# A cross-attention and expert kernel on one core: the prologue in a new order, with contiguous loads and key and query slots filled by DMA

**Trace summary.** One profiled execution on the slowest core, in us unless ns is written; L12 is line 12 of the kernel. 1 busy time (PEld: TensorE's weight loads), 2 busy tenths in 40 slices (PEclk: granted clock), 3 DMA queues, 4 the chain that ended last, 5 costly groups with the idle time before them and its releaser, 6 DMA issues.

```text
span 385.0 us, 7131 instructions
## 1 busy us (share of the span) xinstructions
PE 365.8 (95%) x2732; PEld 228.0 (59%) x2732; DVE 300.1 (78%) x459; ACT 211.4 (55%) x375; POOL 126.2 (33%) x170
## 2 busy tenths in 40 slices
PE   5958999999999999999999999999999799999996
PEld 2756575333333333333733453489899688999985
DVE  6896978799999999999499317076699966787875
ACT  5637533698999899989478857621122231412211
POOL 5040553103043333323233222000277574016800
PEclk9999999699999999999999969999999999999999
DMA  7965880016060514234100200020032213003301
GB/s 240 376 224 204 267 316 5 2 40 189 5 224 4 186 43 143 86 106 125 60 3 3 60 3 3 2 57 2 2 109 85 82 59 107 0 3 93 127 0 54
DMA packets 23465, 35.56 MB, mean 92 GB/s; under 512 B 5620, under 2 KB 17268, under 8 KB 21876
## 3 DMA queue, kind: packets, MB, share of 16 engines
q1 hardware_dynamic: 23432, 35.12, 28.3%
HBM read 27.15 MB, written 7.34 MB: 90 GB/s over the span
## 4 chain that ended last, share of the span: by engine, by line
PE 79%; DVE 12%; issue 3%; ACT 3%; POOL 1%; POOLq 0%; ACTq 0%; DVEq 0%
PE psum L1059 38%; PE psum L1205 17%; PE psum L1129 13%; PE psum L1136 7%; DVE negm L956 5%; PE psum L1147 2%; DVE x_sb L942 2%; ACT PB L716 1%; DVE nt L823 1%; PE psum L1218 1%; DVE KS L924 1%; ACT TMP L761 1%; DVE xn L827 1%; PE psum L1188 1%; PE psum L1071 1%
## 5 line engine op out<-in xcount | busy, mean ns | idle before, releaser
L956 DVE TENSOR_REDUCE negm<-psum 128x1 f32<-128x1024 f32 x128 | 154.1, 1223 | 12.2 <-PE psum L1136 11.6
L716 ACT ACTIVATE PB<-psum 128x512 f32<-128x512 f32 x256 | 138.0, 599 | 34.6 <-PE psum L1129 26.8
L1129 PE MATMUL psum<-QS,KS 64*128 64x512 f32 x256 | 93.3, 466 | 1.1 <-DVE rows L858 0.6
L1136 PE MATMUL psum<-KS,QS 64*128 64x512 f32 x276 | 89.1, 454 | 1.9 <-DVE negm L956 1.6
L1205 PE MATMUL psum<-PB,VA 128*17 128x256 f32 x1024 | 82.3, 396 | 2.1 <-ACT TMP L761 2.1
L731 ACT ACTIVATE PB<-psum 128x512 f32<-128x512 f32 x40 | 22.1, 597 | 98.6 <-PE psum L1059 98.6
L1129 PEld LDWEIGHTS psum<-QS,KS 64*128 64x128 f32 x256 | 38.6, 189 | 52.3 <-ACT PB L716 40.5
L628 POOL TENSOR_SCALAR R<-RAW 128x512 fp32r<-128x512 f32 x32 | 21.5, 670 | 99.7 <-PE psum L1059 75.7
L1059 PE MATMUL psum<-XT,R 128*128 128x512 f32 x192 | 46.7, 392 | 0.0
L1205 PEld LDWEIGHTS psum<-PB,VA 128*17 128x17 f32 x1024 | 17.5, 96 | 46.7 <-issue 35.7
L631 POOL TENSOR_TENSOR R<-RAW,R 128x512 fp32r<-128x512 f32 x32 | 43.2, 1349 | 2.7
(11 more groups left out here) (139 smaller groups left out, 373.4 us busy)
## 6 DMA issues: line engine op xcount, KB each, us to landing
RAW<-in_ew_dram SPq DMA_DIRECT2D x32, 256.0 KB, 2.7
KS<-ks_d SPq DMA_DIRECT2D x24, 256.0 KB
QS<-qs_d SPq DMA_DIRECT2D x48, 128.0 KB
ks_d<-SWH SPq DMA_DIRECT2D x8, 512.0 KB, 4.0
qs_d<-SWH SPq DMA_DIRECT2D x4, 512.0 KB, 5.0
RAW<-in_sw_dram SPq DMA_DIRECT2D x6, 256.0 KB, 2.7
x_sb<-in_x_dram SPq DMA_DIRECT2D x2, 512.0 KB, 6.0
PB<-in_ctxT_dram SPq DMA_DIRECT2D x2, 512.0 KB, 7.2
```

The costliest lines, as they stand in the source:

```text
L716: act.activation(PB[:, n % PR, i * N:(i + 1) * N], bank[t % 3], ACT.Exp, scale=DK ** -0.5).then_inc(exp_done, 1)
L956: dve.tensor_reduce(negm[:, g % 2, r // QT, r % QT:r % QT + 1], psum[:, k0:k0 + 2, :].rearrange("p a n -> p (a n)"), AX.X, ALU.max, negate ...
L1129: pe.matmul(bank[t % 3], KS[s][rows, j, kp * P:(kp + 1) * P], QS[s][rows, j, :], start=True, stop=True).then_inc(scores_done, 1)
L1136: return pe.matmul(ring_bank(("max", m), half), QS[s][rows, j, qt * P:(qt + 1) * P], KS[s][rows, j, :], start=True, stop=True)
```

**Old kernel.**

| | us |
|---|---|
| median of three runs | 385.39 (384.61 to 388.20) |
| profiled execution | 386.84 |
| its span, first to last instruction | 385.0 |
| TensorE busy | 365.8 (95%) |
| VectorE busy | 300.1 (78%) |
| ScalarE busy | 211.4 (55%) |
| GpSimd busy | 126.2 (33%) |

**Task.**

```
x = x + attention(layernorm(x), ctx, ctx)        # 16 heads of 16, softmax over 1024 keys
x = x + ffn(layernorm(x))                        # shared SwiGLU of width 512
                                                 # + 8 experts of width 256, the best two gated per token
attention: softmax((n Wq' + bq)(ctx Wk' + bk)' / 4) (ctx Wv' + bv) Wo' + bo
```

**Modification.**

- **Loads.** The host lays out the context by halves of 512 tokens and the weights so that each partition's data is one piece; x is read as four consecutive tokens per partition, and the output written so. The new order of the queue: key weights, context half 0, x of batch 0, the small constants, context half 1, query weights, value weights, x of batch 1, the context of batch 1. Output weights and bias rows move behind stack 1.
- **Jobs.** K of both head halves over context half 0 come before the turn of batch 0. The turn of batch 1 and the last V job of batch 0 come after the first maximum, the others are dealt out beside the maxima by a table. The B job is gone; the value bias is added to the attention's result of each group, by GpSimd in one more instruction in groups 0 to 5, by VectorE within its two instructions in groups 6 and 7.
- **Slots.** Slot 0 is filled as before; the bias rows of slots 1 and 2 are copied from slot 0 by two DMAs per stack, ahead of the nine loads. `load_bias(0)`, which writes into slot 0, waits for stacks 1 and 2.
- **GpSimd** splits off the low part of batch 1's context, after batch 1 is normalised; the output weights' split comes after the negated maxima.
- **Maxima** are done once.

```diff
-    jobs = [("T", 0, 0, 0), ("T", 0, 1, 0)]
-    for m in range(2):
-        jobs += [("K", 0, m, 0), ("K", 0, m, 1), ("Q", 0, m, 0)]
+    jobs = [("K", 0, 0, 0), ("K", 0, 1, 0), ("T", 0, 0, 0), ("T", 0, 1, 0), ("K", 0, 0, 1), ("Q", 0, 0, 0)]
+    jobs += [("K", 0, 1, 1), ("Q", 0, 1, 0)]
     jobs += [("V", 0, i, 0) for i in range(4)] + [("T", 1, 0, 0), ("T", 1, 1, 0)]
...
-    jobs += [("V", 1, i, 0) for i in range(4)] + [("B", 0, 0, 0)]
+    jobs += [("V", 1, i, 0) for i in range(4)]
...
+    steps = [("split", 0), ("split", 1), ("stats", 0), ("rstd", 0), ("split", 2), ("norm1", 0), ("split", 3)]
+    steps += [("job", 0), ("mid", 0), ("job", 1), ("job", 2), ("job", 3), ("mid", 2), ("mid", 3), ("mid", 1)]
+    steps += [("job", 4), ("mid", 4), ("job", 5), ("mid", 5), ("split", 4), ("job", 6), ("mid", 6)]
+    steps += [("stats", 1), ("rstd", 1), ("job", 7), ("mid", 7), ("norm1", 1), ("job", 8), ("job", 9)]
+    steps += [("split", 5), ("split", 6), ("job", 10)]
+    beside_max = {0: [11], 2: [12, 13], 4: [14], 6: [15], 8: [16], 10: [17], 12: [18], 13: [19],
+                  15: [20], 17: [21], 19: [22], 21: [23]}
     for m in range(LEAD):
         steps.append(("max", m))
-        if m % 2 and n < NJ:
-            steps.append(("job", n))
-            n += 1
-        if m == UG - 3:
-            steps.append(("wo",))
+        steps += [("job", n) for n in beside_max.get(m, [])]
+        if m == 3:
+            steps += [("mid", 12), ("mid", 13)]
...
+            xt = x.rearrange("(b p t) d -> p b t d", b=B, p=P)
+            sp.dma_start(wraw[:, WK], wkT).then_inc(ld_w[WK], 16)
+            sp.dma_start(PB[:, 0, :], ctxT[0]).then_inc(ld_ctx[0], 16)
+            sp.dma_start(x_sb[:, 0:4, :], xt[:, 0]).then_inc(ld_x[0], 16)
             sp.dma_start(small[:, :], smalls).then_inc(ld_small, 16)
+            sp.dma_start(PB[:, 1, :], ctxT[1]).then_inc(ld_ctx[1], 16)
+            sp.dma_start(wraw[:, WQ], wqT).then_inc(ld_w[WQ], 16)
+            sp.dma_start(wraw[:, WV], wvT).then_inc(ld_w[WV], 16)
+            sp.dma_start(x_sb[:, 4:8, :], xt[:, 1]).then_inc(ld_x[1], 16)
+            sp.dma_start(PB[:, 2:4, :], ctxT[2:4].rearrange("c p n -> p c n")).then_inc(ld_ctx[2], 16)
...
                 if g < SLOTS:
-                    sp.wait_ge(ks_init, g + 1)
-                    sp.wait_ge(qs_init[g], 1)
+                    sp.wait_ge(ks_init, 1)
+                    sp.wait_ge(qs_init, 1)
+                    if g:
+                        for stk in (KS, QS):
+                            sp.dma_start(raw(stk[s][BIAS_ROW::RSTEP, :, :]), raw(stk[0][BIAS_ROW::RSTEP, :, :]))\
+                                .then_inc(stk_loaded[s], 16)
...
                     sp.wait_ge(*freed(("negmax", g)))
+                    for s in range(1, SLOTS):
+                        sp.wait_ge(stk_loaded[s], stack_count(s))
...
-                if c == 2:
+                if c == 3:
                     load_stack(0)
                 if c == 5:
                     load_stack(1)
+                    sp.dma_start(woraw, woP).then_inc(ld_wo, 16)
+                    sp.dma_start(rows[:, :], bias_rows.rearrange("(a n) -> a n", a=1).broadcast_to([P, D + NE]))\
+                        .then_inc(ld_rows, 16)
                     load_stack(2)
...
-                elif st[0] == "zero":
-                    pool.memset(raw(QS[st[1]][:, :, :]), 0.0).then_inc(qs_init[st[1]], 1)
...
+                elif st[0] == "split" and splits[st[1]][:2] == ("c", 1):
+                    if st[1] == 5:
+                        pool.wait_ge(xn_ready, 8)
+                    pool.wait_ge(split_hi, st[1] + 1)
+                    c = 2 + splits[st[1]][2]
+                    pool.tensor_tensor(R1[:, 4 + c, :], PB[:, c, :], raw(R1[:, c, :]), ALU.subtract)\
+                        .then_inc(ctx_lo[1], 1)
...
-                    pool.tensor_tensor(RC, U[g % 2], RC, ALU.mult).then_inc(rc_ready, 1)
+                    pool.tensor_tensor(RC, U[g % 2], RC, ALU.mult).then_inc(rc_scaled, 1)
+                    pool.wait_ge(rc_scaled, g - 1)
+                    hg = (g - 2) % HG
+                    pool.tensor_scalar(RC, RC, bv_sb[:, hg:hg + 1], None, ALU.add).then_inc(rc_ready, 1)
...
                 elif n == 0:
-                    act.wait_ge(pool_split, 2)
                     act.wait_ge(w_lo, 3)
-                    act.wait_ge(ctx_lo, 4)
+                    act.wait_ge(ctx_lo[0], 2)
+                    act.wait_ge(ctx_lo[1], 2)
+                elif n == 6:
+                    act.wait_ge(pool_split, 1)
...
-                    for _ in range(1 if m < UG - 4 else 2):
-
-                        maxima(m, 1)
-                        last = maxima(m, 0)
-                    last.then_inc(ring_full, 1)
+                    maxima(m, 1)
+                    maxima(m, 0).then_inc(ring_full, 1)
```

More of the change, by code:

```diff
@@ L135, in around_unit @@
         return todo
[L138 to L142, removed]
-        steps.append(("job", n))
[L144 to L147, removed]
+    steps = [("split", 0), ("split", 1), ("stats", 0), ("rstd", 0), ("split", 2), ("norm1", 0), ("split", 3)]
[5 more added lines that the diff above has]
+                  15: [20], 17: [21], 19: [22], 21: [23]}
     for m in range(LEAD):
         steps.append(("max", m))
-        if m % 2 and n < NJ:
-            steps.append(("job", n))
-            n += 1
-        if m == UG - 3:
-            steps.append(("wo",))
+        steps += [("job", n) for n in beside_max.get(m, [])]
+        if m == 3:
+            steps += [("mid", 12), ("mid", 13)]
         if m == UG + 1:
             steps.append(("negmax", 0))
-    steps += [("job", i) for i in range(n, NJ)] + [("mid", NJ - 1), ("clear",)]
+    steps.append(("clear",))
     for n in range(NU + 6):
@@ L338, in xattn_ffn @@
         ks_init = sem("ks_init")
-        qs_init = [sem(f"qs_init{i}") for i in range(SLOTS)]
+        qs_init = sem("qs_init")
         acc_zero = sem("acc_zero")
@@ L346, in xattn_ffn @@
         w_lo = sem("w_lo")
-        ctx_lo = sem("ctx_lo")
+        ctx_lo = [sem(f"ctx_lo{b}") for b in range(B)]
         pool_split = sem("pool_split")
+        rw_split = sem("rw_split")
         pool_chain = sem("pool_chain")
@@ L525, in _ @@
                 load_chunk(c)
[L526 removed]
+            ot = out.rearrange("(b p t) d -> p b t d", b=B, p=P)
             sp.wait_ge(*freed(("y", NE)))
[L528 removed]
+            sp.dma_start(ot[:, 0], x_sb[:, 0:4, :]).then_inc(stored, 16)
             sp.wait_ge(half_final, 1)
[L530 removed]
+            sp.dma_start(ot[:, 1, 0:2, :], x_sb[:, 4:6, :]).then_inc(stored, 16)
             sp.wait_ge(*freed(("y", LAST_Y)))
[L532 removed]
+            sp.dma_start(ot[:, 1, 2:4, :], x_sb[:, 6:8, :]).then_inc(stored, 16)
             sp.wait_ge(stored, 48)
@@ L972, in _ @@
                     dve.memset(acc, 0.0).then_inc(acc_zero, 1)
-                elif st[0] == "split":
+                elif st[0] == "split" and splits[st[1]][:2] != ("c", 1):
                     split_low(st[1])
@@ L1005, in _ @@
                     dve.wait_ge(*freed(("sums", g)))
-                    dve.tensor_copy(ao[g % HG][0], RC).then_inc(a_hi, 1)
+                    bias = bv_sb[:, g % HG:g % HG + 1]
+                    dve.tensor_scalar(ao[g % HG][0], RC, bias, None, ALU.add).then_inc(a_hi, 1)
                     dve.wait_ge(a_hi, g + 1)
-                    dve.tensor_tensor(ao[g % HG][1], RC, raw(ao[g % HG][0]), ALU.subtract).then_inc(a_lo, 1)
+                    dve.scalar_tensor_tensor(out=ao[g % HG][1], in0=RC, scalar=bias, in1=raw(ao[g % HG][0]),
+                                             op0=ALU.add, op1=ALU.subtract).then_inc(a_lo, 1)
                 elif st[0] == "xpose2":
@@ L1066, in job @@
                     pe.wait_ge(job_free[n % 4], n // 4)
-                if kind == "B":
-                    pe.wait_ge(ld_small, 16)
-                    pe.wait_ge(ld_wo, 16)
-                    for hg in range(HG):
-                        r = pe.matmul(o[:, 0:D], bv_sb[:, hg:hg + 1].broadcast_to([P, P]), woraw[:, hg, :],
-                                      start=(hg == 0), stop=(hg == HG - 1))
-                elif kind == "T":
+                if kind == "T":
                     pe.wait_ge(xn_ready, 4 * b + 4)
```

95 lines of the change are left out of this document (36 added, 59 removed).

**Estimate beforehand.** Bound: GpSimd's zeroing delays VectorE in the prologue, TensorE stops 4.03 us, its clock falls. Terms -2.0 (stack 0), +1.5 (clock fall), -0.4 (stretch), -0.1 make -1.0 us, from 385.39 to 384.4; range 380.3 to 387.4.

**Effect.** The changed kernel took 383.62 us in the median of 20 runs (379.87 to 386.92), the kernel before 385.29 in 20 runs beside it (383.01 to 389.39): 1.67 us less, 0.43% of the medians. The forecast was 384.4, one microsecond less than before. The profiled execution of after took 385.92, its span 384.1, against 386.84 and 385.0.

What follows compares the result with a forecast made beforehand.

Steps and rivals of the forecast that it cites:

- Part 1: Load order: batch 0's x, now third transfer, lands at 6.5 us; a landing up to 7.9 costs nothing more.
- Part 2: Normalising batch 0: GpSimd's power waits for VectorE's context subtraction, ending 12.05 instead of 10.95; normalised at 14.25, was 10.0.
- Part 3: Two K projections fit before the turn, but their evictions queue on VectorE; first query part stored 3.5 us later, at 20.9.
- Part 4: Storing and loading stack 0: it stands at about 30.3, first maximum before at 32.27; gain 2.0 us, from 2.8 to -0.1.
- late end of 32.4: Slow bound for stack 0's arrival: stores in 4.3 us, issues in 5.09, lands in 2.7.
- Part 5: TensorE stops 3.2 us before the first maximum and its clock falls to 0.50; loss 1.5 us, from 0 to 2.3.
- Part 6: Stretch from first maximum to unit 0's maximum: 31.8 against 32.25 us; gain 0.4, from 1.2 to -0.6.
- Edits covered: Moved wo split, context splits, SP queue, bias additions and bias load cost nothing; contiguous output and VectorE's bias within 0.2.
- the clock holds: Rival: TensorE's hole before the first maximum brings no clock fall, the 1.5 us is not paid, 382.9 us; chance 0.19.
- both falls are missed: Rival: no clock fall behind the stop or around 70 us, 380.6 us, 379.8 with stack 0 early; chance 0.24.
- x did not land late: Slower rival: x landing past 7.9 delays the first maximum, 386.7 us, up to 388.8; 0.15 for both slower rivals.
- the stall was on the path: Rival claimed the opposite: the hole at 22.8 goes but stack 0's gate replaces it, 386.5 us; 0.15 for both slower rivals.

Runs made afterwards that it cites:

- again: The changed kernel profiled once more with no edit; 387.13 us in one run.
- fill_real: Changed kernel with batch 0's last V job and batch 1's turn with its VectorE halves moved ahead of the first maximum; 382.72 us median of 7.
- before_zero_late: Kernel before, with GpSimd zeroing query slots 1 and 2 only once batch 1 is normalised; 381.52 us median of 9.
- zero_late_once: before_zero_late with each maximum computed once instead of some doubled; 379.91 us median of 6, 378.24 in a second six.
- x_first_fill: Changed kernel with x loaded first again and 16 unread matmuls in the stop before the first maximum; 379.89 us median of 6.
- x_first: Changed kernel with the old prologue order back: x loaded and normalised first, turn ahead of K projections; 382.13 us median of 12.
- fill_dummy: Changed kernel with 18 unread matmuls in the stop before the first maximum; 378.40 us median of 6, 382.82 of 10 when repeated.
- late_double: Changed kernel with the score matmuls of units 106 to 120 issued twice; 386.64 us median of 12.

**Why the prediction was right, and where its steps were off.**

The forecast was 0.8 us above the median. It rests on what the prologue gives at unit 0: -1.0 forecast, -1.36 in the two profiles, -1.67 in the medians. That it came so close is in part luck: the sums of parts 4 and 6 are right because errors in their terms cancel, and in the second execution of the changed kernel (again) unit 0's maximum is not earlier than before but 0.71 later.

*Part 1, x third: right.* Statistics start at 7.59, right behind the first subtraction with no idle time, so the load was not waited for; I allowed 7.9 for free.

*Part 2, the power waits: right, with its number.* The second context half's subtraction ends at 10.73, and GpSimd's power, begun at 9.69, ends at 11.62: 0.89 behind it, as in the earlier trace rows (0.90). It is spread over 1.93 us, where the power of batch 1 takes 1.01; and in again, where the context half came later and the subtraction began only at 10.62, batch 0's power took 1.03 (from 9.92). The Trainium skill's "SBUF — State Buffer", "Who interferes with whom", has this pair in words (a VectorE instruction with two SBUF inputs against a GpSimd one that reads SBUF), and the trace agrees. The prediction's "with nothing beside it" for the power of batch 1 is not quite so: a SCALAR_TENSOR_TENSOR, with one of its two large inputs in PSUM, ran beside it for 0.57 us in both kernels (in before from 19.97 to 20.54) and did not hold it. Batch 0 is normalised at 13.84 (forecast 14.25).

*Part 3: right.* Two K jobs are done before the turn at 13.90; the first query part is issued for storing at 20.42 (forecast 20.9), 3.06 later than it was ready before (17.36).

*Part 4: the sum right, by four errors that cancel.* The first query part was stored 0.5 earlier than forecast. Stored to loadable took at most 2.83 us (20.42 to 23.25), not 3.8; the last key part ahead of it took 2.97, in the chain of waits of after, whose lines are

```profile
18.35 2.97 DMA ks_d<-SWH
...
24.52 1.46 SPq L458
...
27.29 2.90 DMA QS<-qs_d
```

and the six query loads took 4.74 to issue, not 3.75, as one of them stands there with 1.46 and the others with 0.59. The last landed 2.90 behind its issue at 27.29, I took 2.4 from 27.8. Taken in turn that is -0.5, -1.0, +0.9 and +0.5. First maximum at 30.23 against 30.3. (The late end of 32.4 counts six issues where the forecast counts five up to the last one; counted alike its terms give 20.9 + 4.3 + 4.24 + 2.7 = 32.1.)

*Part 5: the mechanism right, the size of the stop off.* I gave TensorE 7.8 us of work behind the query job and had it stop at 27.1; it stopped at 25.91 (21.44 + 4.47), with a stop of 4.32, not 3.2. The query job ended at 18.89, not 19.35, and the jobs behind it started at 18.72, 20.08 and 21.44, every 1.36 us: I had added up durations of single jobs, 1.5 and 1.6, where they overlap. The price is that of the half speed, not of the length of the stop: 1.34 and 1.79 by the two pairs of experiments, up to 2.1 with the other executions of the same prologue, 1.5 forecast.

*Part 6: the sum right, its halves not seen.* A stretch of 31.85 was forecast without the fall, and the three executions with the stop filled took 31.59, 31.53 and 31.56; with the fall's 1.5 it is 33.35, and after took 32.93. But single maxima alone give 1.7 to 1.8 there (31.60 against 29.92 and 29.76), and the new order's stretch takes the same back (31.56 against 29.92 or 29.76). That this is the work dealt in beside the maxima is argued, as these kernels differ in loads and slots too; for it speaks fill_real, whose stretch, with three of the jobs moved out, would be some 29.9 without its fall. I had the single maxima as "a half of what they free" in a sum that came to 0.4, and so missed that the change seems to give away its second best part.

*Edits covered: right.* GpSimd's additions take 1.57 us, not 1.29, and end at 113.81, ScalarE reads at 115.29. Stack 2's issues end at 45.56 (forecast 44.6), the stores at 54.6 (52), and the bias load goes out at 57.52, where before it went at 57.68.

*The rivals.* That the clock holds, or that both falls are missed, did not come in either profile of after, but neither is a property of the kernel: the fall at 70 was missed once in two. x did not land late (7.59), and the stall was on the path: its removal alone gives 3.68 us at unit 0. Not forecast at all was that the removal would be worth more without the rest.

What the prediction lacked is everything behind the last maximum. It carried the gain at unit 0 unchanged to the end ("what the prologue gains is gained at the end"), and between two executions the late falls move more than the whole change: 175.6 to 179.3 for the same program. The forecast meets the median of 20 runs; the two profiled executions of after lie 1.5 and 2.7 us above it.

So where did the gain of a change this large go? The experiments are a ladder from before to after, and unit 0's maximum at each step, in one execution each, says what the step is worth. Before stands at 64.52. Without the stall (before_zero_late) it is 60.84, -3.68. With single maxima as well (zero_late_once) 58.57, -2.27, of which 0.59 is in the first maximum, which single maxima can't move: so much two executions differ by. With the contiguous loads, the DMA-filled slots and the dealt-out jobs instead, stop filled (x_first_fill), 59.47, +0.90: the first maximum is 0.74 earlier, the stretch 1.64 longer. With the stop left open (x_first) 61.33, +1.86, the fall of the clock. With the new order of the prologue (after) 63.16, +1.83: first maximum 2.25 later, stretch 0.42 shorter. **Six microseconds were to be had at unit 0, and 4.6 of them are given back**: by the stop, by key weights and context ahead of x, and, as far as is argued above, by the jobs beside the maxima. In the two other executions of after's prologue unit 0 stands at 63.26 and 65.23, so the last step can be 2 us larger.

What stays open: what decides in an execution whether the clock falls at 70, 221 and 300. Filling the stop went with no later fall in the two profiles of fill_dummy, but its runs spread up to 388.34, and x_first_fill fell near 62 and near 298 with the stop filled, so that is no effect shown. late_double shows that busier work at 221 can go with no fall there; it doesn't show a cheap way. Filling the stop by real work with the first maxima still fed, on top of x_first, was not tried.

**What to carry to other kernels.**

A stop that is moved is not a stop removed: ask of each reordering which transfer the first dependent instruction will wait for, and keep enough independent work ahead of it to fill that wait; two small edits to the old order were worth more than the new one. Where the same program's late part varies by several microseconds between executions, read a small change at a landmark near to it (here unit 0's maximum, alike to 0.2 us in repeated kernels when the clock held, 2 us apart when it fell in the prologue) and leave the total to many runs.

**What the runs showed of the hardware.**

- The same program's clock falls differ between executions: around 30, 221 and 303 in one, around 14, 31, 68 and 304 in the other. A fall over the thin stretch near 70 costs 2.7 us, late ones 1 to 8 together, the one behind the stop 1.3 to 2.1. The Trainium skill's "TensorE: Matmul & The Clock Gate", "What's actually happening", says that the number of slow matmuls at a kernel's start varies from run to run; these traces show the same of falls in mid-run.
- At a granted clock of 0.50 the six 128x512 matmuls of a K job took 2.93 us, at 1.00 1.65, and VectorE stood still for 2.21 us meanwhile (fill_real).
- A memory fill on GpSimd of 3.56 us held a 128x4 VectorE operation of 0.17 us for 3.11, and did not hold a 128x1024 subtraction with two inputs (2.35 for two in before_zero_late).
